# Two FFN and attention layers on eight cores: half of the gatings and five weight roundings moved from GpSimd to ScalarE

## The chip, the cores and the metric

The kernel runs on the eight cores of one Trainium2 chip. Each core takes two of the 16 sequences ("items") of 256 tokens; nothing is exchanged between cores. The metric is the time of the slowest core in microseconds. Engines: TensorE (PE), VectorE (DVE), ScalarE (ACT), GpSimd (POOL), and SyncE (SP), which only issues DMAs here.

## What is computed

```python
x = x + 0.5 * ffn0(layernorm(x))     # phase 0, "F0"
x = x + attn0(layernorm(x))          # phase 1, "A0"
x = x + 0.5 * ffn0(layernorm(x))     # phase 2, "F0"
x = x + 0.5 * ffn1(layernorm(x))     # phase 3, "F1"
x = x + attn1(layernorm(x))          # phase 4, "A1"
x = x + 0.5 * ffn1(layernorm(x))     # phase 5, "F1"

# ffn0: D = 128, 8 experts of 512, top 2, and a shared expert
def _mlp(x, w_fc, w_proj):
    return jnp.square(jax.nn.relu(x @ w_fc.T)) @ w_proj.T
for e in range(E):
    out = out + _mlp(flat, w_fc[e], w_proj[e]) * combine[:, e:e + 1]
out = out + _mlp(flat, shared_fc, shared_proj)
```

ffn1 has 64 experts of 64 (silu, top 8) and a shared one; attn0 has 16 heads of 64, attn1 16 heads of 8, both with a window of 64 keys. All is float32, and the kernel makes each large product of three: both factors are split into a rounded part ("hi") and the rest ("lo"), and hi·hi + hi·lo + lo·hi is summed (`three`, L1259 to L1261).

## The kernel before

Six phases, two items each. An FFN item is a row of "units": F0 has 18 (`NU0`), each two chunks of 128 hidden columns. Units 0 and 1 are the shared expert and take the plain tokens; units 2 to 17 are four pairs of experts, four units a pair. For an expert the normed tokens xn are multiplied by the square root of the token's gate, since relu(x·s)² = s²·relu(x)². This is the gating, `gated_x` (L593): four instructions of 128x128 a pair, two experts times two token tiles, on GpSimd. TensorE turns the four tiles (`turn_xe`, L1305), ScalarE rounds them (`xe_hi_of`, L718, xehi), VectorE makes the rest (`xe_lo_of`, L1078, xelo), and the pair's up products can start. `TURN_XE` says at which units a pair is turned.

A unit goes: up products on TensorE into one of three banks; relu on ScalarE (L728, r_f); square on ScalarE (L736, h_f); rounding on GpSimd (L606, hhi); rest on VectorE (L1085, hlo); down products on TensorE five units later (`LAG`), summed in one bank over the item. Each engine runs its own list of instructions in order, written out by loops over units; between engines there are only semaphores. A wait at the head of a list so holds all that stands behind it.

While an item runs, the next is prepared at fixed units (`prepare`): x is updated, its statistics taken, 1/std on GpSimd (L577), xn on VectorE (L942), transposes, xthi and xtlo, the router's product, then the gate chain, 17 small VectorE steps (`gate0`) with one exp on ScalarE (L699) and one square root on GpSimd (L582). `GATE_DVE` spreads the 17 steps over VectorE's units 11 to 14. The next item's first pair is gated at units 15 and 16.

Weights come through a ring of four staging buffers, in pieces of 768 columns: 12 for w0 (chunks of F0), 4 for the attention's, 11 for w1 (F1), 2 for the second attention's. A piece is loaded by SP as soon as the low part of the piece four before is made; GpSimd rounds it (`pieces_hi`, L572), VectorE makes the rest (`pieces_lo`, L917). Every second w1 piece is rounded by ScalarE (`BY_ACT`, L777). The last argument of `add_pieces` names the unit. Pieces 0 to 3 are prepared ahead of unit 0. A unit in the first item waits for the low parts of its chunks; phase 3 starts with a wait for those of all w1 pieces.

At the start SP issues in this order: x of item 0, consts (identity, the attention mask, iota; 228 KB), piece 0, the router (36 KB), pieces 1 to 3, x of item 1. VectorE splits the router's weights (L1232, L1235), then makes xtlo (L948).

```python
def gated_x(ph, it, q, e):
    ...
    for j in range(BT):
        ins = nc.gpsimd.tensor_scalar(xe[:, q % 2, e, j, :], xn[:, it, j, :],
                                      gate[:, it, j, 2 * q + e:2 * q + e + 1], 1.0, ALU.mult, ALU.mult)
    ins.then_inc(xe_ready.sem, 1)
```

## Time and profile before

| | |
|---|---|
| median of 3 runs | 424.91 us (424.51 to 426.05) |
| the profiled execution | 424.17 us |
| its span, on the slowest core | 422.2 us (417.9 to 422.2 over the eight) |
| TensorE busy | 362.4 us (86%) |
| VectorE busy | 298.8 us (71%) |
| ScalarE busy | 284.0 us (67%) |
| GpSimd busy | 235.9 us (56%) |
| HBM traffic | 13.80 MB, mean 33 GB/s |

The span runs from the first to the last instruction of a core; the execution's own time has some 2 us around it. The phases lie at about 0 to 88 (F0), 88 to 158 (A0), 158 to 228 us (F0); F1, A1 and F1 follow. A busy share is a mean over all of them.

### The profile page before, as it was taken

The page shows a single profiled execution, that of the slowest core. Times are in us where ns is not written, and L with a number is a line of the kernel's source. Part 1 is how long each engine was busy: PE and PEld are TensorE (multiplying, and loading weights), DVE is VectorE, ACT ScalarE, POOL GpSimd, SP SyncE. Part 2 cuts the span into 40 slices and gives each one's busy share as a digit, 9 for nine tenths or more (in the row PEclk, how much of TensorE's full clock was granted, in tenths as well). Part 3 has the DMA queues.
Part 4 walks back from the last instruction along what each step waited for, and adds up shares of the span by engine and source line. Part 5 has one row for each costly group of instructions (what it writes and reads, how often), then busy time and mean ns, then how long its engine had stood idle before and what let it go on. Part 6 is the DMA issues. An engine that isn't in the chain of part 4 may idle for free.

```text
span 422.2 us, 8610 instructions; the slowest of 8 cores (417.9 to 422.2 us)
## 1 busy us (share of the span) xinstructions
PE 362.4 (86%) x2868; PEld 318.9 (76%) x2868; DVE 298.8 (71%) x882; ACT 284.0 (67%) x671; POOL 235.9 (56%) x351
## 2 busy tenths in 40 slices
PE   1386879999999978896997998999989989898996
PEld 1286868997776757795997987989756657797995
DVE  3678967947646573897699688674768876868753
ACT  1366567758878455883888666766778967676773
POOL 3899799924434346969873064235557751134053
PEclk9999999999999999997898999899969999999999
DMA  7626402100000000222110100000000000000000
GB/s 190 149 87 187 131 2 74 47 31 2 2 2 4 0 2 3 74 77 68 45 57 1 28 1 2 2 0 2 2 2 0 3 2 2 1 2 0 14 2 13
DMA packets 7853, 13.80 MB, mean 33 GB/s; under 512 B 1313, under 2 KB 4130, under 8 KB 7810
## 3 DMA queue, kind: packets, MB, share of 16 engines
q1 hardware_dynamic: 7810, 13.26, 11.4%
q8 instruction: 23, 0.38, 0.3%
q14 instruction: 20, 0.16, 0.1%
HBM read 12.99 MB, written 0.26 MB: 31 GB/s over the span
## 4 chain that ended last, share of the span: by engine, by line
PE 42%; POOL 20%; DVE 19%; issue 12%; ACT 4%; DMA 1%; SPq 0%; DVEq 0%; POOLq 0%; ACTq 0%
PE bank L1259 9%; PE bank L1260 8%; PE bank L1261 8%; POOL xe L593 7%; POOL hhi L606 7%; PE bank L1594 4%; DVE hlo L1085 3%; DVE h_f L1133 3%; PE bank L1617 3%; PE bank L1465 2%; POOL w0hi L572 2%; PE bank L1583 2%; DVE xn L942 2%; PE bank L1560 2%; DVE masked L1162 2%
## 5 line engine op out<-in xcount | busy, mean ns | idle before, releaser
L728 ACT ACTIVATE r_f<-bank 128x512 f32<-128x512 f32 (+1 forms) x140 | 82.2, 587 | 29.6 <-PE bank L1261 28.0
L1085 DVE TENSOR_TENSOR hlo<-h_f,hhi 128x512 fp32r<-128x512 f32 (+1 forms) x108 | 84.3, 794 | 13.0 <-POOL hhi L606 10.9
L666 POOL TENSOR_SCALAR probs<-probs,rsums 128x128 f32<-128x128 f32 (+1 forms) x128 | 51.1, 412 | 44.1 <-DVE rsums L1176 43.8
L609 POOL TENSOR_TENSOR hlo<-h_f,hhi 128x512 fp32r<-128x512 f32 x32 | 42.1, 1320 | 50.4 <-ACT hhi L744 50.4
L1133 DVE TENSOR_TENSOR h_f<-bank,r_f 128x512 f32<-128x512 f32 x64 | 43.9, 689 | 34.8 <-PE bank L1465 31.8
L826 ACT ACTIVATE probs<-masked,negmax 128x128 f32<-128x128 f32 (+1 forms) x128 | 53.5, 421 | 19.1 <-DVE negmax L1162 18.6
L744 ACT ACTIVATE hhi<-h_f 128x512 fp32r<-128x512 f32 (+1 forms) x68 | 42.0, 618 | 34.8 <-DVE h_f L1133 33.9
L606 POOL TENSOR_SCALAR hhi<-h_f 128x512 fp32r<-128x512 f32 x72 | 54.4, 762 | 14.6 <-ACT h_f L736 14.4
L1162 DVE CUSTOM_DVE_ANT_0 masked<-bank,consts 128x128 f32<-128x128 f32 (+1 forms) x128 | 36.0, 319 | 34.6 <-PE bank L1585 34.1
L736 ACT ACTIVATE h_f<-r_f 128x512 f32<-128x512 f32 x72 | 45.4, 632 | 5.5 <-DVE hlo L1085 3.9
L593 POOL TENSOR_SCALAR xe<-xn,gate 128x128 f32<-128x128 f32 x64 | 45.1, 715 | 2.1 <-DVE gate L1015 2.1
L1259 PE MATMUL bank<-xehi,w0hi 128*128 128x256 f32 x128 | 38.8, 303 | 7.8 <-DVE xelo L1078 5.3
L1259 PE MATMUL bank<-hhi,w0hi 128*128 128x256 f32 x144 | 43.0, 299 | 0.6 <-ACT acc_sb L693 0.6
L1259 PE MATMUL bank<-hhi,w1hi 128*128 128x256 f32 x132 | 42.1, 319 | 0.8 <-ACT acc_sb L693 0.8
L1260 PE MATMUL bank<-hlo,w0hi 128*128 128x256 f32 x144 | 41.2, 286 | 0.0
L1259 PE MATMUL bank<-xthi,w1hi 128*128 128x256 f32 x132 | 39.3, 298 | 2.1 <-DVE w1lo L917 2.1
L1261 PE MATMUL bank<-hhi,w0lo 128*128 128x256 f32 x144 | 41.1, 286 | 0.0
L1260 PE MATMUL bank<-xtlo,w1hi 128*128 128x256 f32 x132 | 38.0, 288 | 0.0
L1261 PE MATMUL bank<-xthi,w1lo 128*128 128x256 f32 x132 | 37.8, 286 | 0.0
L577 POOL TENSOR_TENSOR rstd<-var,nhalf 128x2 f32<-128x2 f32 x12 | 9.5, 792 | 50.5 <-DVE var L937 50.5
L1260 PE MATMUL bank<-hlo,w1hi 128*128 128x256 f32 x132 | 36.8, 279 | 0.0
L1261 PE MATMUL bank<-hhi,w1lo 128*128 128x256 f32 x132 | 36.8, 279 | 0.0
(162 smaller groups left out, 1072.2 us busy)
## 6 DMA issues: line engine op xcount, KB each, us to landing
stage<-in_w SPq DMA_DIRECT2D x23, 384.0 KB, 3.2
stage<-in_wqkv SPq DMA_DIRECT2D x4, 384.0 KB, 3.7
wout<-in_wout SPq DMA_DIRECT2D x1, 512.0 KB, 5.1
sel<-in_sel SPq DMA_DIRECT2D x1, 384.0 KB, 6.3
stage<-in_wa SPq DMA_DIRECT2D x1, 384.0 KB, 3.2
x<-in_x SPq DMA_DIRECT2D x2, 128.0 KB, 5.0
wo<-in_wo SPq DMA_DIRECT2D x1, 256.0 KB
out<-x SPq DMA_DIRECT2D x2, 128.0 KB, 2.2
```

What stands on the lines that cost most here:

```text
L593: ins = nc.gpsimd.tensor_scalar(xe[:, q % 2, e, j, :], xn[:, it, j, :], gate[:, it, j, 2 * q + e:2 * q + e + 1], 1.0, ALU.mult, ALU.mult)
L606: nc.gpsimd.tensor_scalar(hi, h, 1.0, 1.0, ALU.mult, ALU.mult).then_inc(hi_made.by(g), 1)
L666: ins = nc.gpsimd.tensor_scalar(p, p, rsums[:, u % PR, t:t + 1], 1.0, ALU.mult, ALU.mult)
L728: nc.scalar.activation(r_f[:, g % RR, 0:n], bank[g % UPB][:, 0:n], func).then_inc(act_made.by(g), 1)
L736: nc.scalar.activation(h_f[:, g % HR, :], r_f[:, g % RR, :], ACT.Square).then_inc(h_made.by(g), 1)
L826: ins = nc.scalar.activation(dst, src, ACT.Exp, bias=negmax[:, u % PR, t:t + 1], scale=-1.0, accum_out=sums[:, u % PR, t:t + 1])
L1085: nc.vector.tensor_tensor(hlo[:, g % RING, 0:n], h_f[:, g % HR, 0:n], hhi[:, g % RING, 0:n].bitcast(F32), ALU.subtract).then_inc(lo_made.b ...
L1133: ins = nc.vector.tensor_tensor(h, bank[gate_bank(ph, it, c)][:], r, ALU.mult)
L1162: ins = nc.vector.tensor_tensor_reduce(out=MASKEDS[a.kind][:, u % MASKED_BUFS, cols], in0=bank[u % 2][:, cols], in1=mask[:, cols], scale=- ...
L1259: nc.tensor.matmul(o, whi, vhi, start=start, stop=False)
L1260: nc.tensor.matmul(o, whi, vlo, start=False, stop=False)
L1261: return nc.tensor.matmul(o, wlo, vhi, start=False, stop=stop)
```

## The change

Five things, in F0 and at the start.

1. The gating of a pair's second expert goes to ScalarE, by an Identity activation with the gate as scale; GpSimd keeps the first. Both engines gate a pair at the same unit (`GATED_X`: pair 0 ahead of or at unit 0, 1 at unit 1, 2 at unit 3, 3 at unit 7; the next item's pair 0 at unit 15). TensorE waits for two semaphores.
2. ScalarE rounds w0 pieces 0, 2, 5, 8 and 11. All w0 pieces from 4 on are rounded one unit sooner.
3. The low part of a piece is made two units after its rounding in F0 too, as in F1 before. For w0 that is one unit later than it was, for the attention's and w1 pieces two.
4. At the start SP loads x, the identity and iota alone (68 KB; the constants are laid out anew), the router, pieces 0 to 3, x of item 1, then the mask.
5. VectorE makes xtlo ahead of the router's split.

```diff
 TURN_XE = {0: 0, 3: 1, 6: 2, 10: 3}
+GATED_X = ((0, 0), (1, 1), (3, 2), (7, 3))
...
+
+def gated_at(it, c):
+
+    jobs = [(it, q) for when, q in GATED_X if when == c and (q or it == 0)]
+    return jobs + ([(1, 0)] if it == 0 and c == NU0 - 3 else [])
...
         consts = place("consts", [P, P + 320 + E0], F32)
-        ident, mask, iota8 = consts[:, 0:P], consts[:, P:P + 320], consts[:, P + 320:P + 320 + E0]
+        ident, iota8, mask = consts[:, 0:P], consts[:, P:P + E0], consts[:, P + E0:P + E0 + 320]
         ident_b = place("ident_b", [P, P], BF16)
...
         down_done = Signal(sem("down_done"), **UNITS)
-        xe_ready = Signal(sem("xe_ready"), F0=E0)
+        xe_ready = Signal(sem("xe_ready"), F0=PAIRS)
+        xe_by_act = Signal(sem("xe_by_act"), F0=PAIRS)
         xe_turned = Signal(sem("xe_turned"), F0=PAIRS)
...
-        P0 = add_pieces(w0_in, flat(w0hi), flat(w0lo), NC0 * 256, lambda n: (0, 0, -1 if n < STAGES else CPP * n // 2 - 4))
+        P0 = add_pieces(w0_in, flat(w0hi), flat(w0lo), NC0 * 256, lambda n: (0, 0, -1 if n < STAGES else CPP * n // 2 - 5))
         PA0 = add_pieces(wqkv_in, wqkv_hi[:], wqkv_lo[:], 3 * HEADS * DH0, lambda n: (0, 1, 3 + 3 * n))
...
-        BY_ACT = [i for i in range(*P1) if (i - P1[0]) % 2 == 0]
+        BY_ACT = [0, 2, 5, 8, 11] + [i for i in range(*P1) if (i - P1[0]) % 2 == 0]
...
             sp.dma_start(x[:, 0:BT, :], xv[:, 0:BT, :]).then_inc(dma_x[0], 16)
-            sp.dma_start(consts[:], const_in).then_inc(dma_ident, 16)
-            piece_in(0)
+            sp.dma_start(consts[:, 0:P + E0], const_in[:, 0:P + E0]).then_inc(dma_ident, 16)
             sp.dma_start(router[:], router_in).then_inc(dma_router, 16)
-            for i in range(1, STAGES):
+            for i in range(STAGES):
                 piece_in(i)
             sp.dma_start(x[:, BT:TILES, :], xv[:, BT:TILES, :]).then_inc(dma_x[1], 16)
+            sp.dma_start(consts[:, P + E0:P + E0 + 320], const_in[:, P + E0:P + E0 + 320]).then_inc(dma_const, 16)
             for i in range(STAGES, P0[1]):
...
-            def gated_x(ph, it, q, e):
+            def gated_x(ph, it, q):
...
                 for j in range(BT):
-                    ins = nc.gpsimd.tensor_scalar(xe[:, q % 2, e, j, :], xn[:, it, j, :],
-                                                  gate[:, it, j, 2 * q + e:2 * q + e + 1], 1.0, ALU.mult, ALU.mult)
+                    ins = nc.gpsimd.tensor_scalar(xe[:, q % 2, 0, j, :], xn[:, it, j, :],
+                                                  gate[:, it, j, 2 * q:2 * q + 1], 1.0, ALU.mult, ALU.mult)
                 ins.then_inc(xe_ready.sem, 1)
...
                     if PHASES[ph] == "F0":
-                        if c == 0 and it == 0:
-                            gated_x(ph, it, 0, 0)
-                            gated_x(ph, it, 0, 1)
-                        if c in (0, 1, 2, 3, 6, 7):
-
-                            gated_x(ph, it, (c + 6) // 4 if c > 1 else 1, c % 2)
-                        if NU0 - 3 <= c < NU0 - 1 and it == 0:
-                            gated_x(ph, 1, 0, c - (NU0 - 3))
+                        for item, q in gated_at(it, c):
+                            gated_x(ph, item, q)
                     if c == 6 and (ph, it) == (3, 0):
...
+            def gated_x(ph, it, q):
+
+                act.wait_ge(gate_dve.sem, gate_dve.at(ph, it, gate_dve.per["F0"]))
+
+                if xe_turned.past(ph, it, q - 1):
+                    act.wait_ge(xe_turned.sem, xe_turned.at(ph, it, q - 1))
+                for j in range(BT):
+                    ins = nc.scalar.activation(xe[:, q % 2, 1, j, :], xn[:, it, j, :], ACT.Identity,
+                                               scale=gate[:, it, j, 2 * q + 1:2 * q + 2])
+                ins.then_inc(xe_by_act.sem, 1)
+
...
-                        act.wait_ge(y_done.sem, y_done.at(2, 0, 0))
+                        if i in range(*P1):
+                            act.wait_ge(y_done.sem, y_done.at(2, 0, 0))
                         nc.scalar.activation(hi, stage[:, i % STAGES, 0:n], ACT.Copy).then_inc(w_hi_by_act, 1)
...
                         act_of(ph, it, c, ACT.Relu)
+                    if (ph, it, c) == (2, 0, 0):
+                        gated_x(ph, it, 0)
                     if c in TURN_XE and (ph, it, c) != (0, 0, 0):
...
                     square_of(ph, it, c)
+                    if (ph, it, c) == (0, 0, 0):
+                        gated_x(ph, it, 0)
                     if (ph, it, c) == (0, 0, 1):
                         xe_hi_of(ph, it, 0)
+                    for item, q in gated_at(it, c):
+                        if (ph, item, q) != (0, 0, 0) and (item, q) != (0, 0):
+                            gated_x(ph, item, q)
                     prepare(ph, it, c)
...
             xt_hi_of(0, 0, MISC)
+            pieces_hi(0, 0, -1)
             gate_act_of(0, 0)
...
-                for i in piece_at.get((ph, it, step - (2 if PHASES[ph] == "F1" else 0)), ()):
+                for i in piece_at.get((ph, it, step - 2 if step >= 2 else -2), ()):
                     piece_lo(i)
...
             xn_of(0, 0)
+            xt_lo_of(0, 0, MISC)
             dve.wait_ge(dma_ident, 16)
...
                                         ALU.subtract).then_inc(router_split, 1)
-            xt_lo_of(0, 0, MISC)
-
...
             def turn_xe(ph, it, q):
-                pe.wait_ge(xe_ready.sem, xe_ready.at(ph, it, 2 * q + 2))
+                pe.wait_ge(xe_ready.sem, xe_ready.at(ph, it, q + 1))
+                pe.wait_ge(xe_by_act.sem, xe_by_act.at(ph, it, q + 1))
                 if q < 2 and it == 0 and ph:
```

On GpSimd, from the rounding of the first pieces to unit 2 of the first item, before:

```order
L572 TENSOR_SCALAR w0hi<-stage 128x768 x4
L582 TENSOR_TENSOR g_sq<-g_w,phalf 128x4
L593 TENSOR_SCALAR xe<-xn,gate 128x128 x6
L606 TENSOR_SCALAR hhi<-h_f 128x512
L593 TENSOR_SCALAR xe<-xn,gate 128x128 x2
L606 TENSOR_SCALAR hhi<-h_f 128x512
L572 TENSOR_SCALAR w0hi<-stage 128x768
L593 TENSOR_SCALAR xe<-xn,gate 128x128 x2
L606 TENSOR_SCALAR hhi<-h_f 128x512
L572 TENSOR_SCALAR w0hi<-stage 128x768
L593 TENSOR_SCALAR xe<-xn,gate 128x128 x2
```

and with the change:

```order
L580 TENSOR_SCALAR w0hi<-stage 128x768 x2
L590 TENSOR_TENSOR g_sq<-g_w,phalf 128x4
L601 TENSOR_SCALAR xe<-xn,gate 128x128 x2
L614 TENSOR_SCALAR hhi<-h_f 128x512
L580 TENSOR_SCALAR w0hi<-stage 128x768
L601 TENSOR_SCALAR xe<-xn,gate 128x128 x2
L614 TENSOR_SCALAR hhi<-h_f 128x512 x2
L601 TENSOR_SCALAR xe<-xn,gate 128x128 x2
```

Of six gatings (xe) ahead of the first hhi two are left, and of four roundings ahead of the square root (g_sq) two.

On ScalarE, at the end of the first item, from the relu of unit 14 to the next item's first xehi, before (r_f is a relu, h_f a square):

```order
L728 ACTIVATE r_f<-bank 128x512
L736 ACTIVATE h_f<-r_f 128x512
L728 ACTIVATE r_f<-bank 128x512
L736 ACTIVATE h_f<-r_f 128x512
L728 ACTIVATE r_f<-bank 128x512
L736 ACTIVATE h_f<-r_f 128x512
L728 ACTIVATE r_f<-bank 128x512
L736 ACTIVATE h_f<-r_f 128x512
L728 ACTIVATE r_f<-bank 128x512
L718 ACTIVATE xehi<-bank 128x512
```

and with the change:

```order
L741 ACTIVATE r_f<-bank 128x512
L749 ACTIVATE h_f<-r_f 128x512
L741 ACTIVATE r_f<-bank 128x512
L749 ACTIVATE h_f<-r_f 128x512
L719 ACTIVATE xe<-xn,gate 128x128 x2
L741 ACTIVATE r_f<-bank 128x512
L749 ACTIVATE h_f<-r_f 128x512
L741 ACTIVATE r_f<-bank 128x512
L749 ACTIVATE h_f<-r_f 128x512
L741 ACTIVATE r_f<-bank 128x512
L731 ACTIVATE xehi<-bank 128x512
```

The two gatings of the next item's first pair now stand between the square of unit 15 and the relu of unit 16; they wait for the last step of the gate chain.

On VectorE, at the end of the second item of phase 2 (w1lo is the low part of the last w1 piece, parts the end of the F1 gate chain), before:

```order
L1085 TENSOR_TENSOR hlo<-h_f,hhi 128x512
L917 TENSOR_TENSOR w1lo<-stage,w1hi 128x768
L1064 CAST parts<-e_a 128x4x32
L1066 TENSOR_TENSOR e_sig<-e_a,parts 128x128
L1068 CAST parts<-e_sig 128x4x32
L1085 TENSOR_TENSOR hlo<-h_f,hhi 128x512 x4
```

and with the change:

```order
L1107 TENSOR_TENSOR hlo<-h_f,hhi 128x512
L1086 CAST parts<-e_a 128x4x32
L1088 TENSOR_TENSOR e_sig<-e_a,parts 128x128
L1090 CAST parts<-e_sig 128x4x32
L1107 TENSOR_TENSOR hlo<-h_f,hhi 128x512 x2
L939 TENSOR_TENSOR w1lo<-stage,w1hi 128x768
L1107 TENSOR_TENSOR hlo<-h_f,hhi 128x512 x2
```

The low part moved from ahead of the end of the gate chain to behind it and behind two more hlo.

## Rows read from the trace of the kernel before

**Rows 1.** The page: busy time, and the chain that ended last by line.

```profile
PE 362.4 (86%) x2868; PEld 318.9 (76%) x2868; DVE 298.8 (71%) x882; ACT 284.0 (67%) x671; POOL 235.9 (56%) x351
...
PE bank L1259 9%; PE bank L1260 8%; PE bank L1261 8%; POOL xe L593 7%; POOL hhi L606 7%; PE bank L1594 4%; DVE hlo L1085 3%; DVE h_f L1133 3%; PE bank L1617 3%; PE bank L1465 2%; POOL w0hi L572 2%; PE bank L1583 2%; DVE xn L942 2%; PE bank L1560 2%; DVE masked L1162 2%
```

**Rows 2.** Busy us by engine (instructions), granted clock, DMA share and GB/s, by stretch.

```profile
23.20:49.80 26.60, 20.43 (x158) 19.49 (x158) 22.31 (x39) 17.51 (x31) 24.07 (x27) 1.00 0.52 142
49.80:61.10 11.30, 8.15 (x66) 7.69 (x65) 8.55 (x22) 6.30 (x11) 10.35 (x15) 1.00 0.12 35
61.10:86.40 25.30, 24.14 (x198) 23.11 (x198) 20.56 (x31) 20.16 (x35) 24.08 (x30) 1.00 0.21 63
164.90:187.20 22.30, 19.79 (x162) 18.87 (x161) 18.55 (x39) 19.23 (x34) 18.41 (x26) 1.00 0.21 61
187.20:200.60 13.40, 9.29 (x62) 8.79 (x62) 10.64 (x21) 6.31 (x12) 13.07 (x17) 0.82 0.23 74
200.60:204.90 4.30, 4.30 (x30) 4.30 (x30) 3.05 (x4) 3.59 (x7) 4.29 (x7) 0.76 0.10 24
...
21.60:88.00 66.40, 55.92 (x437) 53.49 (x438) 54.62 (x93) 45.36 (x80) 61.10 (x73) 1.00 0.31 88
157.80:228.50 70.70, 59.84 (x468) 57.74 (x468) 54.46 (x109) 52.65 (x93) 54.95 (x76) 0.95 0.16 49
...
196.00:198.00 2.00, 2.00 (x12) 2.00 (x10) 2.00 (x3) 1.15 (x3) 2.00 (x2) 0.50 0.00 0
```

**Rows 3.** GpSimd's timeline: start, length, instruction [idle before <-releaser].

```profile
16.07 3.53 POOL L593 TENSOR_SCALAR xe<-xn,gate 128x128 f32<-128x128 f32 x6 [0.73 <-DVE gate L1015]
...
22.25 2.36 POOL L593 TENSOR_SCALAR xe<-xn,gate 128x128 f32<-128x128 f32 x2
...
190.44 2.31 POOL L593 TENSOR_SCALAR xe<-xn,gate 128x128 f32<-128x128 f32 x2 [0.33 <-DVE gate L1015]
```

**Rows 4.** ScalarE's groups by form over the span: busy us, mean ns.

```profile
L728 ACT ACTIVATE r_f<-bank 128x512 f32<-128x512 f32 x136 | 80.7, 593 | 29.5 <-PE bank L1261 28.0
...
L846 ACT ACTIVATE qk_v<-bank,bqk 128x256 f32<-128x256 f32 x16 | 6.6, 467 | 0.6 <-PE bank L1261 0.6
...
L777 ACT ACTIVATE w1hi<-stage 128x768 fp32r<-128x768 f32 x6 | 5.0, 830 | 0.0
...
L858 ACT ACTIVATE v<-bank 128x128 f32<-128x128 f32 x4 | 1.1, 276 | 0.3 <-PE bank L1545 0.3
```

**Rows 5.** VectorE's timeline, and its hlo group in 0 to 90 us.

```profile
7.87 0.68 DVE L1232 CAST router<-router 128x8 fp32r<-128x8 f32 x2 [1.99 <-DMA router<-in_router]
...
15.79 0.17 DVE L1015 TENSOR_TENSOR gate<-g_m 128x16 f32<-128x16 f32 x1
...
53.56 0.18 DVE L1015 TENSOR_TENSOR gate<-g_m 128x16 f32<-128x16 f32 x1
...
186.85 0.69 DVE L1085 TENSOR_TENSOR hlo<-h_f,hhi 128x512 fp32r<-128x512 f32 x1
...
L1085 DVE TENSOR_TENSOR hlo<-h_f,hhi 128x512 fp32r<-128x512 f32 x36 | 31.0, 881 | 4.3 <-POOL hhi L606 4.3
```

**Rows 6.** ScalarE's timeline: xehi of the first pair, phase 0 and seam of phase 2.

```profile
20.11 0.60 ACT L718 ACTIVATE xehi<-bank 128x512 fp32r<-128x512 f32 x1 [4.66 <-PE bank L1305]
...
195.20 0.60 ACT L718 ACTIVATE xehi<-bank 128x512 fp32r<-128x512 f32 x1 [3.05 <-PE bank L1305]
```

**Rows 7.** TensorE's timeline, the rows after its longer waits.

```profile
57.21 0.66 PE L1305 MATMUL bank<-consts,xe 128*128 128x128 f32 x4 [3.01 <-POOL xe L593]
...
194.51 0.66 PE L1305 MATMUL bank<-consts,xe 128*128 128x128 f32 x4 [3.56 <-POOL xe L593]
...
198.93 0.58 PE L1259 MATMUL bank<-xehi,w0hi 128*128 128x256 f32 x1 [0.55 <-DVE xelo L1078]
...
228.51 0.38 PE L1259 MATMUL bank<-xthi,w1hi 128*128 128x256 f32 x1 [2.12 <-DVE w1lo L917]
...
229.66 0.42 PE L1314 MATMUL bank<-ident_b,parts 128*96 128x128 bf16 x4 [0.53 <-DVE parts L1068]
```

More of the change, by code:

```diff
@@ L1196, in attention_item @@
                 if it == 0:
-                    dve.wait_ge(dma_const, 64)
+                    dve.wait_ge(dma_const, 80)
                 xt_at, xn_at, stats_at = (a.xt_step + 1, a.add_step + 3, a.add_step + 1) if it == 0 else (A_XT, A_XN, A_STATS)
@@ L1399, in tail @@
                         pe.wait_ge(w_lo, PA0[1])
-                        pe.wait_ge(dma_const, 64)
+                        pe.wait_ge(dma_const, 80)
                 for n in range(max(LAG, len(jobs))):
@@ L1722 @@
     k0 = np.arange(128)[None, :]
-    const[:, 128:256] = np.where((k0 <= q) & (k0 > q - WINDOW), 0, MASKED)
+    const[:, 136:264] = np.where((k0 <= q) & (k0 > q - WINDOW), 0, MASKED)
     k1 = np.arange(64, 256)[None, :]
-    const[:, 256:448] = np.where((k1 <= q + P) & (k1 > q + P - WINDOW), 0, MASKED)
-    const[:, 448:456] = np.arange(8)[None, :]
+    const[:, 264:456] = np.where((k1 <= q + P) & (k1 > q + P - WINDOW), 0, MASKED)
+    const[:, 128:136] = np.arange(8)[None, :]
     sel = np.zeros((P, 17, P), np.float32)
```

## The prediction

> **What bounds the kernel now.** I read the page first. TensorE is busy 86% of the span, GpSimd only 56%, yet in the chain that ended last two of its lines have 7% each, the most of any line outside TensorE: L593 (the gatings xe = xn × gate) and L606 (the rounding h -> hhi) [rows 1]. A 56% engine on the chain means that it bounds some stretches and not others. Busy time by stretch shows which [rows 2]. The stretches begin and end at starts of ScalarE's relu of a unit. In the first item of the first FFN, units 2 to 15 (23.2 to 49.8), GpSimd is busy 24.07 of 26.6 us, VectorE 22.31, TensorE 20.43, ScalarE 17.51. The same units in phase 2, where no w0 piece is prepared, take 22.3 us. From unit 15 of an item to unit 2 of the next it takes 11.3 and 13.4 us, again with GpSimd nearly full. In the second item of phase 0 (61.1 to 86.4) TensorE is busy 24.14 of 25.3 us: nothing much is to be had there.
>
> The timeline of GpSimd tells why it is full: six gatings take 3.53 us (0.59 each), and two that run beside VectorE's subtractions take 2.36 and 2.31 [rows 3]. The timeline of TensorE shows the price at the seams: 3.01 and 3.56 us idle until a pair of gated x was ready [rows 7]. In phase 2 the granted clock then stands at 0.50 (the 1.2 GHz level) at 196 to 198, after that idle time [rows 2].
>
> **The change, part by part.** It removes nothing. It moves 32 of 64 gatings (16 pairs, one expert of each) and five of the 12 w0 roundings from GpSimd to ScalarE, and VectorE's low parts of all weight pieces later. Prices on ScalarE [rows 4]: a 768-column rounding 0.83. A gating of 128 columns has no row. From below stands the 128x128 copy at 0.28, from above the 256-column Identity with an operand per partition at 0.47. I take 0.28, since the shape is the same; 0.47 would add 0.4 us for each two gatings. ScalarE so gets 32 × 0.28 + 5 × 0.83 = 13.1 us.
>
> 1. *Start, up to unit 2 of the first item: -2.4 us.* The router's load is now third, behind 196 KB rather than behind 740 KB. It held VectorE 1.99 us, until 7.87 [rows 5]. Now VectorE first makes xtlo (about 7.1 to 7.5), then the four router instructions, 1.0 us as now, and the low part of piece 0. The gate chain that ended in `gate` at 15.96 should end 0.8 us sooner. ScalarE rounds pieces 0 and 2 ahead of its exp. Piece 2 should have landed by about 10 and the exp isn't wanted before about 10.6, so I cost that at nothing; if the piece comes at 11, the exp is late by about 1. The first pair then needs two gatings on each engine side by side rather than four in line: 2 × 0.59 = 1.2 less. xehi began at 20.11 [rows 6]; without its queue (0.4 more for slack at the transposes) unit 2 starts 2.4 sooner. Bounds: -1.2 (the gatings alone) and -3.2.
> 2. *Units 2 to 15 of the first item: -3.4.* GpSimd loses three roundings and four gatings (half of eight), at their present, stretched lengths some 3.7 + 3.0 us, and falls to about 17.4 of 26.6: no bound any longer. ScalarE rises to 17.51 + 3 × 0.83 + 4 × 0.28 = 21.1. VectorE's 22.31 shrinks a little, as its subtraction hlo takes 0.88 in the mean here against 0.69 where GpSimd is quiet [rows 5]; about 20.8. TensorE needs 20.4. Three engines within 4%, all in order and each waiting for the others, don't run full: in phase 2 TensorE was busy 19.79 of 22.30, 89% [rows 2]. 20.7/0.89 = 23.2, against 26.6. Bounds: 0 (VectorE is the bound as it is) and -6.2 (TensorE's 20.4).
> 3. *Seam of phase 0, unit 15 to unit 2: -1.8.* `gate` ends at 53.74 [rows 5]; GpSimd gated both experts with two roundings between, so TensorE turned them only at 57.21. Now two gatings each. But on ScalarE they stand behind unit 15 and ahead of the relu of unit 16, and wait there for the whole gate chain, about 2 us. Behind them are queued relu and square of 16 and 17 and the relu of unit 0, 5 × 0.6 = 3.1 us with their gaps [rows 4], and only then xehi: 53.74 + 0.6 + 3.1 = 57.4 against 57.9 before, xelo right behind and ahead of a quiet GpSimd. VectorE, 20.8 rather than 22.3 in the stretch before, should also bring the gate nearer. Unit 2 follows at 59.4 rather than 61.1. Bounds: 0 and -3.0 (the whole idle time).
> 4. *Second item of phase 0: -0.5.* TensorE's own 24.14 leaves at most 1.1.
> 5. *Phase 2, first item: -1.5.* Three gated pairs stood ahead of hhi of units 0 to 3; now half. At its beginning TensorE is busy with the output projection, so the pair 0 that is ready sooner gives nothing. Bounds 0 and -2.5 (22.30 - 19.79).
> 6. *Seam of phase 2: -3.5.* As in 3, xehi at 190.4 + 0.6 + 3.1 = 194.1 rather than 195.20 [rows 3, 6]. Then VectorE had a low part (L917) ahead of xelo at unit 1 of the next item, and GpSimd four gatings and a rounding ahead of hhi of units 0 and 1; TensorE began unit 2 only at 198.9 [rows 7]. The low part now comes one unit after xelo. xelo at 195.1 to 195.8, relu of unit 2 at about 197.1 against 200.6. Bounds 0 and -6.0.
> 7. *Units 2 to 4 behind that seam: -1.0.* They take 4.3 us, the first part at half clock; with a shorter idle time ahead 3.3. Bounds 0 and -1.2.
> 8. *Entry into phase 3: +0.6.* The low part of the last w1 piece stood at unit 15, ahead of the end of the gate chain; phase 3 waits for it, and did until 228.51, then 0.53 more for `parts` [rows 7]. It now stands at unit 17, behind the gate chain and two more hlo (2 × 0.65 = 1.3). `parts` no longer waits; the first product does. Net +1.3 - 0.53 = +0.8, and 0.2 back from shorter neighbours. Bounds -0.5 and +2.0.
>
> Sum: -2.4 - 3.4 - 1.8 - 0.5 - 1.5 - 3.5 - 1.0 + 0.6 = -13.5 us. The profiled execution took 424.2 us (span 422.2): 410.7. The median of the runs is 0.7 higher: **411 us**, rounded down by 0.4. Attention and phases 3 to 5 keep their instructions, at nothing.
>
> *A rule set beside the rows.* Of the two gatings in 22.25 to 24.61 the row shows only that they took 1.18 each, twice those at 16.07 [rows 3]. The Trainium skill (SBUF — State Buffer, Who interferes with whom) says that a VectorE instruction with two SBUF inputs and a GpSimd instruction that reads SBUF contend for one port, which ScalarE does not share. With that, what is taken from GpSimd also frees VectorE in full, and term 2 would be -6.2 rather than -3.4.
>
> **The rivals.**
> A. *VectorE is the bound behind GpSimd.* For it: 22.31 of 26.6 busy, and its low parts of the pieces are all kept. Against it: a fifth of hlo's time here is stretch. Then terms 2 and 5 fall to about -1.4 in all: 411 + 3.5 = 414.5.
> B. *The wait for the gate on ScalarE takes the place of the wait for GpSimd.* Five ScalarE instructions stand behind it at both seams. For it: the calculation in 3 leaves xehi only 0.5 us sooner. Against it: TensorE has units and downs to do meanwhile. Terms 3, 6 and 7 then give 1.0 in all instead of 6.3: 416.3.
> C. *VectorE is freed in full.* When GpSimd stops reading beside it, every subtraction takes its short time and TensorE sets the pace: -2.8 more, 408.2. For it: the twofold gatings and 0.88 against 0.69. This is what the page cited above would make of it.
> D. *Slower: ScalarE becomes the bound.* Place: both F0 phases. Price: a gating on ScalarE. ScalarE had 66.4 - 45.4 + 70.7 - 52.7 = 39.0 us free in the two phases [rows 2]. The five pieces take 4.2 of them; (39.0 - 4.2) / 32 = 1.09 us for a gating is the point from which it decides. At 1.3 each ScalarE gets 41.6 + 4.2 = 45.8 us: 6.8 over, less 0.8 from the router's load: 431. Against it: no 128x128 row of ScalarE is near.
> That the change doesn't do what it says is out: the orders above show it.
>
> **How the numbers follow.** Forecast 0.56, A 0.12, B 0.14, C 0.12, D 0.04, something outside these 0.02. The forecast's own spread, with half of the bounds' distance used at a time, is some 4 us either way. The range 405 to 418 holds C, A and B and leaves D and the farther bounds out. What a measurement here can tell from no change is 0.5%, 2.1 us, which is 422.8 to 427.0. Faster by more than that: all but D and a failure of nearly every term, 0.93; within it 0.03; slower 0.04.
>
> **What would show it.** In the new profile: `gate` of the first item by about 15.2 and xehi by 18; units 2 to 15 in 23 us with GpSimd under 18 of them; gatings on ScalarE near 0.28; in each seam one wait of ScalarE for `gate` of about 2 us ahead of unit 16, and no idle time of TensorE over 2 us before the transposes; the entry into phase 3 waiting for a w1 low part. I am wrong if units 2 to 15 still take over 25 us (A), if unit 2 comes over 10.5 us after unit 15 in both seams (B), or if ScalarE is busy over 95% in a stretch (D).

## The result, and the profile after

The change made the kernel faster: median 419.04 us (418.08 to 419.85) against 424.87 for the kernel before beside it, ratio 0.9865 (95% interval 0.9838 to 0.9892), 5.8 us less. That is well below the forecast gain, and the time lies outside the range. The profiled execution took 419.76 us, its span 418.0 on core 1 (413.4 to 418.0 over the eight).

The page of the changed kernel, its busy shares and its chain by engine:

```profile
PE 364.0 (87%) x2868; PEld 320.9 (77%) x2868; DVE 298.2 (71%) x882; ACT 294.8 (71%) x708; POOL 210.3 (50%) x314
...
PE 50%; DVE 22%; issue 11%; POOL 9%; ACT 5%; DMA 2%; SPq 1%; DVEq 0%; POOLq 0%; ACTq 0%
```

Against [rows 1], GpSimd has lost 25.6 us of work and ScalarE gained 10.8; GpSimd's gatings are at 2% of the chain, where they had 7%.

Where the time went is read from stretches between starts of ScalarE's relu (L728 before, L741 now), on the slowest core of each profile. The last column has the change of the median over all eight cores, of which each trace holds the rows. The milestones are single executions: the first row runs from 21.0 to 22.1 over the 48 cores of the six profiles that share its code, so a difference of under 1 us in it between two cores says little.

| stretch, us | before | after | change | forecast | eight cores |
|---|---|---|---|---|---|
| 1. start to unit 2 | 23.23 | 22.03 | -1.20 | -2.4 | -1.19 |
| 2. unit 2 to 15, phase 0 | 26.57 | 22.54 | -4.03 | -3.4 | -4.11 |
| 3. unit 15 to next item's 2 | 11.32 | 11.20 | -0.12 | -1.8 | -0.77 |
| 4. second item, 2 to 17 | 25.30 | 23.74 | -1.56 | -0.5 | -0.97 |
| to unit 2 of phase 2 | 78.47 | 78.48 | 0.0 | 0 | 0.0 |
| 5. unit 2 to 15, phase 2 | 22.35 | 21.73 | -0.62 | -1.5 | -0.62 |
| 6. unit 15 to next item's 2 | 13.37 | 12.81 | -0.56 | -3.5 | -0.59 |
| 7. units 2 to 4 behind it | 4.27 | 5.19 | +0.92 | -1.0 | +1.40 |
| units 4 to 17 | 21.92 | 21.75 | -0.17 | 0 | -0.22 |
| 8. unit 17 to phase 3's first | 2.55 | 4.41 | +1.86 | +0.6 | +2.23 |
| sum | | | -5.47 | -13.5 | |

What follows phase 3's first relu takes 189.8 to 193.5 us on the cores of before and 190.1 to 194.1 on those of after; the difference between the two slowest cores there (+1.2 us) lies within that spread.

Busy time of each engine in stretches of the changed kernel (columns: stretch, its length, PE, PEld, DVE, ACT, POOL, each with its instructions, then granted clock, DMA share, GB/s):

```profile
22.00:44.60 22.60, 21.42 (x158) 20.41 (x158) 20.39 (x37) 19.47 (x38) 18.53 (x20) 1.00 0.54 149
44.60:55.80 11.20, 8.27 (x66) 7.66 (x65) 9.34 (x23) 7.35 (x16) 8.30 (x12) 1.00 0.24 72
179.70:192.50 12.80, 8.19 (x61) 7.78 (x60) 11.49 (x18) 7.35 (x16) 11.42 (x13) 0.89 0.20 61
192.00:194.00 2.00, 2.00 (x12) 2.00 (x11) 1.27 (x2) 1.44 (x3) 0.13 (x1) 0.50 0.17 15
```

The first row is the gain: GpSimd is busy 18.53 us of 22.6 where it was 24.07 of 26.6 [rows 2], and TensorE, at 95%, sets the pace. The others are where the forecast gain didn't come: nobody is full in the seam of phase 0, VectorE is busy 90% of the one of phase 2, and behind that one TensorE's clock is again at 0.50, its 1.2 GHz level.

ScalarE's timeline in both seams (start, us, engine, line, operation, idle time before and who ended it):

```profile
49.09 0.70 ACT L719 ACTIVATE xe<-xn,gate 128x128 f32<-128x128 f32 x2 [2.70 <-DVE gate L1037]
...
52.47 0.59 ACT L731 ACTIVATE xehi<-bank 128x512 fp32r<-128x512 f32 x1
...
183.26 0.69 ACT L719 ACTIVATE xe<-xn,gate 128x128 f32<-128x128 f32 x2 [2.29 <-DVE gate L1037]
...
186.63 0.59 ACT L731 ACTIVATE xehi<-bank 128x512 fp32r<-128x512 f32 x1
```

VectorE's timeline in the two seams:

```profile
48.88 0.17 DVE L1037 TENSOR_TENSOR gate<-g_m 128x16 f32<-128x16 f32 x1
48.98 1.29 DVE L1107 TENSOR_TENSOR hlo<-h_f,hhi 128x512 fp32r<-128x512 f32 x2
51.39 2.71 DVE L1107 TENSOR_TENSOR hlo<-h_f,hhi 128x512 fp32r<-128x512 f32 x3 [1.13 <-POOL hhi L614]
54.02 0.68 DVE L1100 TENSOR_TENSOR xelo<-bank,xehi 128x512 fp32r<-128x512 f32 x1
...
180.94 1.37 DVE L939 TENSOR_TENSOR w1lo<-stage,w1hi 128x768 fp32r<-128x768 f32 x1
182.23 0.58 DVE L1033 TENSOR_TENSOR g_m<-g_m,g_sq 128x16 f32<-128x16 f32 x1
...
183.05 0.17 DVE L1037 TENSOR_TENSOR gate<-g_m 128x16 f32<-128x16 f32 x1
183.14 1.29 DVE L1107 TENSOR_TENSOR hlo<-h_f,hhi 128x512 fp32r<-128x512 f32 x2
185.56 1.10 DVE L1107 TENSOR_TENSOR hlo<-h_f,hhi 128x512 fp32r<-128x512 f32 x1 [1.13 <-POOL hhi L614]
186.58 1.36 DVE L939 TENSOR_TENSOR w1lo<-stage,w1hi 128x768 fp32r<-128x768 f32 x1
187.87 2.32 DVE L1107 TENSOR_TENSOR hlo<-h_f,hhi 128x512 fp32r<-128x512 f32 x2
190.11 0.68 DVE L1100 TENSOR_TENSOR xelo<-bank,xehi 128x512 fp32r<-128x512 f32 x1
```

And what TensorE waits for in the seams and at the entry into phase 3:

```profile
54.76 0.39 PE L1280 MATMUL bank<-xehi,w0hi 128*128 128x256 f32 x1 [1.15 <-DVE xelo L1100]
...
184.99 0.66 PE L1327 MATMUL bank<-consts,xe 128*128 128x128 f32 x4 [1.55 <-POOL xe L601]
...
190.84 0.58 PE L1280 MATMUL bank<-xehi,w0hi 128*128 128x256 f32 x1 [3.06 <-DVE xelo L1100]
...
223.21 0.39 PE L1280 MATMUL bank<-xthi,w1hi 128*128 128x256 f32 x1 [4.13 <-DVE w1lo L939]
```

Before, TensorE's idle time stood ahead of the transposes, for gated x, 3.01 and 3.56 us [rows 7]. Now it is at most 1.55 there, and 1.15 and 3.06 ahead of unit 2, for xelo. In phase 2 xelo begins 3.5 us after xehi, though it needs nothing else: VectorE is at an hlo when xehi starts, and then makes a w1 low part and two more hlo. Another w1 low part stands within the gate chain, at 180.94. The wait at the entry was 2.12 + 0.53 [rows 7] and is 4.13.

### The profile page after: what moved, and what is told of

The parts are those of the page before. It is cut to its first block, busy times and chain, and to the rows that moved or that the text cites. A ratio compares the mean times of both kernels' runs of the same rounds, so it can differ in the third digit from the quotient of the medians.

```text
span 418.0 us, 8626 instructions; the slowest of 8 cores (413.4 to 418.0 us)
## 1 busy us (share of the span) xinstructions
PE 364.0 (87%) x2868; PEld 320.9 (77%) x2868; DVE 298.2 (71%) x882; ACT 294.8 (71%) x708; POOL 210.3 (50%) x314
## 3 DMA queue, kind: packets, MB, share of 16 engines
q1 hardware_dynamic: 7954, 13.26, 11.4%
## 4 chain that ended last, share of the span: by engine, by line
PE 50%; DVE 22%; issue 11%; POOL 9%; ACT 5%; DMA 2%; SPq 1%; DVEq 0%; POOLq 0%; ACTq 0%
PE bank L1280 11%; PE bank L1281 10%; PE bank L1282 10%; DVE hlo L1107 5%; PE bank L1616 4%; POOL hhi L614 4%; DVE h_f L1155 3%; PE bank L1639 3%; PE bank L1487 2%; PE bank L1605 2%; POOL xe L601 2%; PE bank L1582 2%; DMA stage<-in_w 2%; DVE xn L964 2%; PE bank L1607 2%
## 5 line engine op out<-in xcount | busy, mean ns | idle before, releaser
L741 ACT ACTIVATE r_f<-bank 128x512 f32<-128x512 f32 (+1 forms) x140 | 81.9, 585 | 19.9 <-PE bank L1282 18.8
L614 POOL TENSOR_SCALAR hhi<-h_f 128x512 fp32r<-128x512 f32 x72 | 60.6, 845 | 28.7 <-ACT h_f L749 27.6
L585 POOL TENSOR_TENSOR rstd<-var,nhalf 128x2 f32<-128x2 f32 x12 | 10.5, 877 | 53.2 <-DVE var L959 53.2
L1282 PE MATMUL bank<-xehi,w0lo 128*128 128x256 f32 x128 | 37.2, 291 | 0.0
L1281 PE MATMUL bank<-xelo,w0hi 128*128 128x256 f32 x128 | 37.2, 291 | 0.0
```

The lines of the kernel that those rows point to most:

```text
L614: nc.gpsimd.tensor_scalar(hi, h, 1.0, 1.0, ALU.mult, ALU.mult).then_inc(hi_made.by(g), 1)
L741: nc.scalar.activation(r_f[:, g % RR, 0:n], bank[g % UPB][:, 0:n], func).then_inc(act_made.by(g), 1)
L1281: nc.tensor.matmul(o, whi, vlo, start=False, stop=False)
L1282: return nc.tensor.matmul(o, wlo, vhi, start=False, stop=stop)
```

## The experiments

Two theories for the missing gain. **Low parts:** VectorE's low parts of w1 pieces 4 and 10, two units later by the change, stand in places where someone waits. **ScalarE's wait** (rival B): its gatings at unit 15 hold five of its instructions. To these came a third, **VectorE's order:** xelo is late since hlo 15 to 17 stand ahead of it, and hlo 15 waits for hhi behind GpSimd's gating. All ratios are to the kernel before; the changed kernel has 0.9865.

**e1: ScalarE gates the next pair two units later.** It reaches the wait only behind the relu and square of unit 17, so that nothing of the item is held by it; GpSimd's half stays.

```diff
-                        if (ph, item, q) != (0, 0, 0) and (item, q) != (0, 0):
+                        if (ph, item, q) != (0, 0, 0) and (item, q) != (0, 0) and item == it:
                             gated_x(ph, item, q)
+                    if c == NU0 - 1 and it == 0:
+                        gated_x(ph, 1, 0)
```

> The changed kernel, but ScalarE gates the next item's first pair behind the square of unit 17 instead of ahead of the relu of unit 16, so that the relus and squares of units 16 and 17 run while the gate chain is still under way. Theory 1 (ScalarE's wait for the gate, with four instructions queued behind it, has taken the place of the wait for GpSimd at both seams): xehi of that pair comes 1.5 to 2 us sooner after unit 15 at each seam, total 415.5 to 416.5 us against 419.0. Theory 2 (VectorE's own queue ahead of xelo sets the seams): xehi comes sooner but xelo hardly, total 418 to 419.

Measured 419.16 us, 0.9858 (0.9828 to 0.9888): no change. The relief is there and has no effect. ScalarE and VectorE in the seam of phase 0:

```profile
51.52 0.60 ACT L731 ACTIVATE xehi<-bank 128x512 fp32r<-128x512 f32 x1 [0.28 <-PE bank L1329]
```

```profile
51.13 3.13 DVE L1109 TENSOR_TENSOR hlo<-h_f,hhi 128x512 fp32r<-128x512 f32 x3 [1.13 <-POOL hhi L614]
54.18 0.68 DVE L1102 TENSOR_TENSOR xelo<-bank,xehi 128x512 fp32r<-128x512 f32 x1
```

xehi comes 0.95 us sooner on the clock of the span (unit 15 was 0.3 sooner too), xelo no sooner: VectorE is at hlo. In phase 2, counted from unit 15's relu, xehi comes 0.7 sooner and xelo at the same 10.38. The seams take 11.61 and 12.45, against 11.20 and 12.81. ScalarE's wait costs nothing as long as VectorE is no sooner free.

**e2: both gatings of that pair on GpSimd again,** all others as in the change.

```diff
-                for j in range(BT):
-                    ins = nc.gpsimd.tensor_scalar(xe[:, q % 2, 0, j, :], ...
+                for e in range(1 + (it == 1 and q == 0)):
+                    for j in range(BT):
+                        ins = nc.gpsimd.tensor_scalar(xe[:, q % 2, e, j, :], ...
...
```

> The changed kernel, but the next item's first pair is gated by GpSimd alone (four instructions at unit 15), ScalarE never waits for the gate chain. Theory 1 (ScalarE's wait is the cost of the seams): ScalarE's idle time of 2.3 to 2.7 us ahead of unit 16 is gone, GpSimd's four gatings take 1.5 to 2.5 us more than two, net 0 to -1.5 us: 417.5 to 419. Theory 2 (VectorE's queue): the hlo of units 15 to 17 wait for GpSimd the longer, +0.5 to +2 us: 419.5 to 421.

Measured 421.80, 0.9914 (0.9887 to 0.9941), 0.5% above the change, with intervals that just touch. GpSimd gates in 2.30 us rather than 1.61 and hhi 15 comes behind that, so VectorE waits 1.82 (52.22) rather than 1.13, and the seams are 12.30 and 13.44. In phase 0 that is 1.1 us for the split, on each of the eight cores. In phase 2 xelo comes 0.7 later after unit 15; the seam there also depends on the clock (see e3).

**e3: w1 low parts 4 and 10 undone.** These two are made at the unit of their rounding, as before; nothing else is altered.

```diff
-                for i in piece_at.get((ph, it, step - 2 if step >= 2 else -2), ()):
-                    piece_lo(i)
+                for i in range(STAGES, len(pieces)):
+                    when = [k for k, v in piece_at.items() if i in v][0]
+                    lag = 0 if i in (P1[0] + 4, P1[1] - 1) else 2
+                    if (ph, it, step) == (when[0], when[1], when[2] + lag):
+                        piece_lo(i)
```

> The changed kernel, but two low parts of w1 pieces (the one rounded at unit 15 of each item of phase 2) stand where they stood before the change, at unit 15 rather than 17. Theory 1 (these two are in VectorE's queue ahead of what TensorE waits for: xelo in the seam, the first product of phase 3): TensorE's wait of 4.1 us at the entry of phase 3 falls to 2 to 2.7, the one of 3.1 us for xelo in the seam to about 1.7 and the stretch at half clock behind it shortens; total 415 to 416.5. Theory 2 (VectorE is full there whatever its order): the two waits stay and the total is 418.5 to 419.5.

Measured 415.67, 0.9778 (0.9755 to 0.9801): faster than the change by 3.4 us, with intervals that don't meet. VectorE and TensorE:

```profile
185.81 3.34 DVE L1110 TENSOR_TENSOR hlo<-h_f,hhi 128x512 fp32r<-128x512 f32 x3 [0.86 <-POOL hhi L614]
189.07 0.68 DVE L1103 TENSOR_TENSOR xelo<-bank,xehi 128x512 fp32r<-128x512 f32 x1
```

```profile
189.80 0.39 PE L1283 MATMUL bank<-xehi,w0hi 128*128 128x256 f32 x1 [0.23 <-DVE xelo L1103]
...
217.67 0.39 PE L1283 MATMUL bank<-xthi,w1hi 128*128 128x256 f32 x1 [1.51 <-DVE w1lo L942]
219.12 0.46 PE L1339 MATMUL bank<-ident_b,parts 128*96 128x128 bf16 x4 [0.84 <-DVE parts L1093]
```

The idle time ahead of unit 2 falls from 3.06 to 0.23 us and the seam from 12.81 to 11.54; units 2 to 4 take 3.98 rather than 5.19, at granted clock 1.00 (stretch 190.8 to 194.8) where the change had 0.61 on its slowest core, and 0.50 up to 196; the entry takes 2.56 rather than 4.41. That is 1.3 + 1.2 + 1.85 = 4.3 us in the profile, of which 3.4 are in the medians.

Not all of it is the order on VectorE. In this profile TensorE had the half clock ahead of unit 2 instead of behind it. The rows are stretches of e3's slowest core (3), then of its core 0:

```profile
186.00:188.00 2.00, 2.00 (x11) 2.00 (x10) 2.00 (x3) 1.41 (x3) 2.00 (x3) 0.50 0.39 141
190.80:194.80 4.00, 4.00 (x37) 4.00 (x37) 2.87 (x4) 3.95 (x9) 3.98 (x6) 1.00 0.35 102
```

```profile
186.50:188.50 2.00, 2.00 (x19) 2.00 (x18) 1.81 (x2) 1.93 (x5) 2.00 (x4) 1.00 0.47 169
```

At half clock the products ahead of unit 2 took longer and so filled the wait: 0.23 us were left of it, where cores at full clock, such as core 0, were idle for 1.77 us. xelo comes 9.8 us after unit 15's relu on all eight cores of e3 and 10.4 on all eight of the change. So the order gives 0.6 us in the seam and 2.2 at the entry (median of eight cores 2.55, against 4.78); what else the seam and units 2 to 4 gained is the clock. Units 2 to 4 took 3.96 or 3.97 us on six cores of e3 and 4.8 to 4.9 on two; in the change they took 4.1 to 5.3 on all eight. Whether the shorter wait keeps the clock up isn't shown: in e1 three cores waited 2.8 us there and took 3.96 too.

**e4: all w1 low parts where they were.** The edit is that of e3 with `i in range(*P1)`.

> The changed kernel, but all low parts of w1 pieces stand where they stood before the change, the one of unit 0 of the second item too. Theory 1: the entry of phase 3 gains as in e3_w1lo_two, but the low part at unit 0 is again ahead of xelo, for which it is worth about 1.3 us: 416.5 to 418. Theory 2 (the place of low parts doesn't matter): 418.5 to 419.5.

Measured 415.38, 0.9770 (0.9745 to 0.9796), the same as e3 within the interval. But the time is made up otherwise. VectorE:

```profile
181.68 0.17 DVE L1040 TENSOR_TENSOR gate<-g_m 128x16 f32<-128x16 f32 x1
...
184.88 3.33 DVE L1110 TENSOR_TENSOR hlo<-h_f,hhi 128x512 fp32r<-128x512 f32 x3 [0.86 <-POOL hhi L614]
188.14 1.36 DVE L942 TENSOR_TENSOR w1lo<-stage,w1hi 128x768 fp32r<-128x768 f32 x1
189.42 0.68 DVE L1103 TENSOR_TENSOR xelo<-bank,xehi 128x512 fp32r<-128x512 f32 x1
```

Without the low part at 180.94 the gate is ready sooner (its last step starts 3.1 us after unit 15's relu rather than 3.3) and units 2 to 15 take 21.09 rather than 21.73; but a low part stands ahead of xelo again, TensorE waits 1.54 and the seam is 12.53.

**e5: both engines gate the next pair after unit 17,** on top of e3 and of e1's edit for ScalarE: if VectorE's wait for hhi 15 behind GpSimd's gating holds xelo, this removes it.

```diff
-                            gated_x(ph, item, q)
+                            if item == it:
+                                gated_x(ph, item, q)
...
+                if PHASES[ph] == "F0" and it == 0:
+                    gated_x(ph, 1, 0)
```

> e3_w1lo_two, with the gating of the next item's first pair moved to the end of the item on both engines: on ScalarE behind the square of unit 17, on GpSimd behind the hhi of unit 17. Theory 3 (the seams are set by VectorE's queue ahead of xelo, and that queue waits because hhi 15 stands behind GpSimd's gating, which waits for the gate chain): hhi 15 and 16 are made during that wait, VectorE's wait of 1.13 us for hhi goes and xelo comes 1.5 to 2 us sooner after unit 15 at each seam, total 412 to 413.5 us against 415.7. Rival (gate chain to xe to transposes to xehi is the longer way, and each us of later gating is a us of later unit 2): seams unchanged or 0.5 longer, total 415.5 to 417.

Measured 421.03, 0.9911 (0.9887 to 0.9934): 5.4 us slower than e3. The remedy made it worse. GpSimd in the seam of phase 0, and TensorE in both:

```profile
50.98 2.09 POOL L601 TENSOR_SCALAR xe<-xn,gate 128x128 f32<-128x128 f32 x2
```

```profile
53.12 0.66 PE L1335 MATMUL bank<-consts,xe 128*128 128x128 f32 x4 [3.01 <-POOL xe L601]
...
191.07 1.12 PE L1335 MATMUL bank<-consts,xe 128*128 128x128 f32 x4 [5.43 <-POOL xe L601]
```

The gatings came 1.8 us later than in the change (50.98 against 49.16), and the seams took 14.16 and 14.30. TensorE waits for gated x again, in phase 0 as long as before the change (3.01) and in phase 2 longer (5.43 against 3.56). VectorE's wait for hhi 15 is gone and xelo follows xehi by 0.6 us, as the theory had it; but xehi itself comes 10.1 us after unit 15 in phase 2, where e3 had 7.1. And with xelo made by 193.5, unit 2's first product began only at 195.2: 18 products (up products on the plain tokens, and down products) stand in TensorE's list between the transposes and unit 2, and were held with them. So a seam has two ways that both have to be short: gate, gatings, transposes, TensorE's queue behind them, xehi; and hhi and hlo 15 to 17. What shortens one by holding the other gains nothing.

**e6: all gatings on GpSimd again,** with the order of before; roundings, low parts and loads as in the change.

```diff
-        xe_ready = Signal(sem("xe_ready"), F0=PAIRS)
-        xe_by_act = Signal(sem("xe_by_act"), F0=PAIRS)
+        xe_ready = Signal(sem("xe_ready"), F0=E0)
...
-                        for item, q in gated_at(it, c):
-                            gated_x(ph, item, q)
+                        if c == 0 and it == 0:
+                            gated_x(ph, it, 0, 0)
+                            gated_x(ph, it, 0, 1)
+                        if c in (0, 1, 2, 3, 6, 7):
...
```

> The changed kernel with all 64 gatings on GpSimd, at the units of before; the five roundings on ScalarE, the loads and the places of the low parts stay as changed. If the split of the gatings is what relieved units 2 to 15 of the first item, that stretch goes from 22.5 back to 25 or more, and the total to 423 to 425. If the roundings did it, the stretch stays under 24 us and the total is 420 to 421.5.

Measured 423.27, 0.9960 (0.9941 to 0.9978): 0.95% slower than the change, so the gatings carry most of its gain. Units 2 to 15 of phase 0 take 23.63; the seam of phase 0 13.04, more than before the change, and the entry into phase 3 5.83; the seam of phase 2 takes 12.75, no more than in the change.

The start must be read over the cores. It was 23.16 on the slowest core, as before the change, but 21.95 to 22.43 on the other seven; the medians are 23.05 before, 22.04 here and 21.87 in the change. So what e6 keeps, the loads, the order of xtlo and the two roundings on ScalarE, brings 1.0 us: `gate` starts at 14.6 in the median rather than 15.6. The split shows behind it: from `gate` to unit 2 it is 7.4 us on every core of before and of e6, and 6.75 in the change, 0.7 less.

**e7: the five w0 roundings on GpSimd again,** the rest as in the change.

```diff
-        BY_ACT = [0, 2, 5, 8, 11] + [i for i in range(*P1) if (i - P1[0]) % 2 == 0]
+        BY_ACT = [i for i in range(*P1) if (i - P1[0]) % 2 == 0]
```

> The changed kernel with all w0 roundings on GpSimd again; gatings, loads and low parts as changed. If the roundings did half of the work (3 of them, about 3.7 us of GpSimd's time in the stretch, against 3.0 for four gatings), units 2 to 15 of the first item take 24 to 25 us and the total is 420.5 to 421.5. If GpSimd is no bound any longer after the gatings alone, the stretch stays at 22.5 to 23.3 and the total at 419 to 419.8. The start should gain 0.3 us where the exp no longer waits for piece 2.

Measured 420.61, 0.9895 (0.9871 to 0.992). It lies 0.3% above the change, with intervals that overlap, so the total doesn't settle it; the stretch does. The two parts in units 2 to 15 of phase 0, e6 first:

```profile
23.20:46.80 23.60, 20.66 (x158) 19.50 (x158) 21.30 (x38) 18.60 (x34) 21.01 (x24) 1.00 0.52 143
```

```profile
21.90:45.80 23.90, 21.13 (x158) 19.94 (x158) 21.81 (x38) 18.22 (x36) 20.69 (x22) 1.00 0.51 141
```

Before, 26.57; without the split of the gatings 23.63, without the roundings on ScalarE 23.88, with both 22.54 (over the cores 23.6 to 23.9, 23.9, and 22.4 to 22.8). So undoing one costs 1.1 and undoing the other 1.3 of the 4.0 us. The other 1.6 isn't assigned: both kernels keep the earlier roundings and later low parts, which may be worth something by themselves, or the two reliefs of GpSimd may overlap, as TensorE is near its bound with both. No run separates these.

**e8: e5 with piece 1 rather than 2 rounded by ScalarE at the start,** to free the exp of piece 2's landing.

```diff
-        BY_ACT = [0, 2, 5, 8, 11] + ...
+        BY_ACT = [0, 1, 5, 8, 11] + ...
```

> e5_late_both, with ScalarE rounding piece 1 instead of piece 2 at the start, so that its exp doesn't stand behind a piece that lands at 10.6 us. If that wait was on the way of the gate chain (0.24 us of VectorE's idle time, and piece 1's low part right behind its rounding), gate comes 0.2 to 0.5 us sooner, total 0.3 under e5_late_both; if not, the same.

Measured 420.76, 0.9906 (0.9877 to 0.9934), against 0.9911 for e5: no difference in the total beyond the interval. The exp ran at 9.49, where e5 had 10.72, and the start took 21.18 against 21.52; in the median of eight cores it is 21.30 against 21.63, with ranges that overlap. GpSimd then rounded pieces 2 and 3 (1.75 us from 10.51) and made the square root at 12.96, where e5 had it at 13.29: of 1.2 us at the exp 0.3 are left there.

## Why the prediction was wrong, by its own steps

**Step 6 failed, and with it 7 and 8.** xehi came where the step put it, 6.9 us after unit 15's relu (194.1 - 187.2; measured 186.63 - 179.72). The step that failed is the next one, xelo at 195.1, right behind it: that is 7.9 after the relu, and it came at 10.4. "The low part now comes one unit after xelo" holds for the piece that stood at unit 0. But the piece rounded at unit 15, whose low part had been ahead of unit 15's hlo, has it now at unit 17, and thus in xelo's way. Of a shifted series I followed the one piece that left the place and not the one that came in. e3 undoes this and the same for the last piece: xelo comes 0.6 sooner. The other 1.9 of the 2.5 us remain with the three hlo that stand ahead of xelo in VectorE's list: in e1 xehi is sooner and xelo isn't, and in e5, where they are made ahead of it, xelo follows xehi by 0.6. In place of -3.5 the change gave -0.56; e3's seam gained 1.8 against before.

**Step 7** took a shorter idle time ahead for granted, and the 4.3 us of one core for those of all. The idle time ahead of unit 2 became 3.06 us, from 0.55 [rows 7]; the granted clock was 0.50 behind it, and units 2 to 4 cost 0.92 more instead of 1.0 less. But before the change only cores 6 and 7 took 4.3 us; the other six took 3.38, at full clock, so that on them nothing was to be had. Core 3 of before:

```profile
200.20:203.50 3.30, 3.30 (x31) 3.30 (x30) 2.15 (x3) 3.27 (x6) 3.30 (x5) 1.00 0.21 80
```

With the gatings split, no core of any run takes less than 3.94, at full clock too: ScalarE is busy for 3.27 of 3.30 us here and for 3.95 of 4.00 in e3, where two gatings (0.69) stand ahead of unit 4's relu. With all gatings on GpSimd (e6) all eight cores take 3.38.

**Step 8** had the right sign and place and was sized too low: +1.86 for +0.6, within its upper bound of 2.0 on the slowest core and just past it, +2.23, in the median of eight. The last low part waits not for two hlo only: VectorE has the steps of the `parts` calculation, stretched hlo (1.10 and 0.85 each) and then 0.94 for the part itself, from 222.21. e3 takes the whole of it back.

**Step 3:** -0.12 for -1.8. ScalarE's wait was 2.70 us for the 2 forecast, and the queue behind the gatings as long as said (49.09 to 52.47). Two things were missing. The gate ended 4.5 us after unit 15's relu, later than the 3.9 of before: the w0 low part, one unit later, and the last steps stand behind hlo. And xelo was taken to follow xehi at once, "ahead of a quiet GpSimd"; it came 1.55 later, behind three hlo of 0.90 each. e1 and e5 show that neither ScalarE's wait nor VectorE's alone is the bound. The core that the step was read from was also a fast one: before the change the seam took 11.3 to 11.4 us on three cores and 11.9 to 12.6 on the five whose clock fell to 0.50 behind the wait for gated x (0.55 in 58 to 61 on core 3). With the change it is 11.2 on all eight, at 1.00, so the median gains 0.77.

**Step 1:** -1.20, its bound. GpSimd's first gatings one by one, before:

```profile
16.07 1.79 POOL L593 TENSOR_SCALAR xe<-xn,gate 128x128 f32<-128x128 f32 x1 [0.73 <-DVE gate L1015]
17.85 1.75 POOL L593 TENSOR_SCALAR xe<-xn,gate 128x128 f32<-128x128 f32 x5
```

and with the change, with VectorE's two low parts:

```profile
15.56 1.79 POOL L601 TENSOR_SCALAR xe<-xn,gate 128x128 f32<-128x128 f32 x1 [0.73 <-DVE gate L1037]
17.33 0.36 POOL L601 TENSOR_SCALAR xe<-xn,gate 128x128 f32<-128x128 f32 x1
...
15.37 1.82 DVE L939 TENSOR_TENSOR w0lo<-stage,w0hi 128x768 fp32r<-128x768 f32 x2
```

The 0.59 was a mean over one gating of 1.79, which lasts until VectorE's low parts are done, and five of 0.35. The long one is the first and stays; the two taken away are short ones, worth 0.7 rather than the 1.2 of the sum. That is the 0.7 from `gate` to unit 2 (see e6). The gate itself started 0.5 us sooner than before on these two cores, for 0.8 forecast; over the six profiles that share the code its median is 14.8, which is 0.8 sooner than the 15.6 of before. ScalarE's exp waited for piece 2, which landed at 10.62 rather than by 10. The 0.4 for slack at the transposes didn't come.

**Steps 2, 4 and 5.** Step 2 was right in mechanism and close in size, -4.03 for -3.4: TensorE reached 95%, more than the 89% borrowed from phase 2. Step 4 was too small, -1.56 for -0.5. I took TensorE's 24.14 us of busy time as a floor; with the same 198 products and the same granted clock of 1.00 it is busy 23.18 of 23.7 us now. The busy time of a pipelined engine with modelled ends isn't a floor to the tenth. Step 5 was too large, -0.62 for -1.5: a w1 low part in the gate chain; e4, without it, has -1.26.

**The prices.** ScalarE, all instructions by form (count | busy, mean ns | idle before):

```profile
L719 ACT ACTIVATE xe<-xn,gate 128x128 f32<-128x128 f32 x32 | 11.0, 392 | 7.8 <-DVE gate L1037 7.8
...
L791 ACT ACTIVATE w0hi<-stage 128x768 fp32r<-128x768 f32 x5 | 4.2, 843 | 4.8 <-DMA stage<-in_w 4.8
```

A gating took 392 ns for the 280 assumed, between the bounds of 0.28 and 0.47. Over 32 gatings that is 3.6 us more than assumed. ScalarE has the time for it in units 2 to 15 and is short of it in units 2 to 4 of phase 2 (step 7). The rounding is as priced.

**The signs.** Missed: `gate` by 15.2 (15.28 on the slowest core), xehi by 18 (18.91), GpSimd under 18 us in units 2 to 15 (18.53), gatings near 0.28. Seen: units 2 to 15 in under 23, one wait of ScalarE in each seam, no wait over 2 us before the transposes, the entry waiting for a w1 low part.

**The rivals.** A (VectorE the bound): false in its place, units 2 to 15. B's sign was seen: unit 2 came 11.2 and 12.8 us after unit 15, over 10.5 in both seams. It had the size right for the seams, and the mechanism wrong: e1 removes ScalarE's wait and the time stays. D (ScalarE the bound): false as a whole, at 392 ns and 19.47 of 22.6 us. C (VectorE freed in full) is false. The groups of 22 to 56 us, before and after, on VectorE:

```profile
L1085 DVE TENSOR_TENSOR hlo<-h_f,hhi 128x512 fp32r<-128x512 f32 x15 | 13.2, 889 | 0.3 <-POOL hhi L606 0.3
```

```profile
L1107 DVE TENSOR_TENSOR hlo<-h_f,hhi 128x512 fp32r<-128x512 f32 x17 | 14.1, 850 | 3.0 <-POOL hhi L614 3.0
```

and on GpSimd:

```profile
L606 POOL TENSOR_SCALAR hhi<-h_f 128x512 fp32r<-128x512 f32 x14 | 10.6, 762 | 0.0
```

```profile
L614 POOL TENSOR_SCALAR hhi<-h_f 128x512 fp32r<-128x512 f32 x18 | 15.4, 860 | 4.1 <-ACT h_f L749 3.4 <-PE bank L1282 0.7
```

hlo fell by 39 ns only, and hhi rose by 98. VectorE's subtractions still meet GpSimd's instructions, now hhi more often than gatings and roundings. The Trainium skill (SBUF — State Buffer, Who interferes with whom) says that the two contend for a port; the trace agrees that they stretch each other, while less work on GpSimd didn't free VectorE here.

**What stays open.** Not tried: the last three steps of the gate chain one unit sooner, xelo ahead of hlo 17, w0 low parts one unit sooner, and the low parts' shift alone on the kernel before. So what remains in the seams (11.2 and 11.5 us in e3) is named, but how much of it can be had is not shown. Nor is it shown how much of step 2 is owed to the order of roundings and low parts, and why one core of a run has the half clock where another has not. The spans of a run's cores differ by some 4 us, so stretches are read from the cores and the totals from the medians.

## What to carry to other kernels

When a step of a periodic series is shifted, list for each place where someone waits what moved in as well as what left; here two instructions of 1.4 us and 0.9 us on VectorE, in the way of xelo and of a phase's first product, cost 3.4 of the some 8 us that were missing, part of it by way of the clock. Before a mean is used as a price, look at its single instructions: of six gatings one was five times as long as the others, and the change took away short ones. Read a stretch on all cores before it goes into a sum: one core's seam or clock was not that of the others. And where two ways lead into a join, removing a wait from the one with idle time behind it gives nothing: ask which queue the last needed operand stands in.
